# First feed-forward: combine weights spread between the up products; mixed-head attention: the values' mixing in four parts, another order in its first pair

## The chip, the cores and the metric

The kernel runs on one core of a Trainium2 chip. Its time is device microseconds of one launch, from three timed runs, beside one execution that the hardware profiler recorded. Engines are named as in the profile: PE is TensorE (PEld its weight loads), DVE VectorE, ACT ScalarE, POOL GpSimd, SP the engine whose queue starts most transfers.

## The reference

A decoder of two layers, six stages, each followed by a residual and a layer norm. `x` is 8 batches of 100 tokens of 256 numbers. The change touches the third and the fourth stage:

```python
def _L0_ffn_ref(x, rW1, rb1, rW2, rb2, We1, be1, We2, be2):      # 4 experts, hidden 1024
    rh = gelu(x @ rW1 + rb1)
    router_probs = softmax(rh @ rW2 + rb2)
    expert_weights, expert_indices = top_k(router_probs, 2)
    combine_w = (one_hot(expert_indices) * expert_weights[..., None]).sum(axis=2)
    for e in range(E):
        h = gelu(xi @ We1[e] + be1[e])
        out = out + (h @ We2[e] + be2[e]) * combine_w[..., e:e + 1]

def _L1_attn_ref(x, w_qkv, w_pre, w_post, w_out, b_out):         # 16 heads of 16
    q, k = apply_rope(q), apply_rope(k)
    dots = einsum('bhij,gh->bgij', q @ k.T * scale, w_pre)
    attn = einsum('bhij,gh->bgij', softmax(dots), w_post)
    return (attn @ v) @ w_out.T + b_out
```

## The kernel before

Each engine has its own instruction stream, written out by hand; within a stream the order is that of the code, and between streams there are only semaphores. The stages are called a0, x0, f0, a1, x1, f1; f0 is the first feed-forward, a1 the mixed-head attention. Numbers that enter a product are split into an upper part in the short float format and a lower one (names ending in H and L), and a product is three matmuls: upper by upper, upper by lower, lower by upper (`mm3`).

In f0, TensorE first projects the router (8 groups into 8 PSUM banks), then takes the logits (32 small matmuls, L1801), then for each of four experts 16 up products and 4 outputs. The up product m (`hidden`) covers 128 of the 1024 hidden numbers for 400 of the 800 tokens: two halves of three matmuls of 400 columns, into PSUM bank m mod 4. ScalarE takes it through Gelu into `h` and copies it to its upper part `hH` (`upper`), VectorE subtracts to get `hL` (`lower`). Gelu of product m waits until `hL` of product m - 4 is done, because `h` has four buffers; product m waits for Gelu of m - 4. An output (`outputs`) is 24 matmuls of 400 columns over eight of the hidden tiles; the second pair of outputs of an expert waits for all 16 `hL`. VectorE multiplies each by the combine weights `cwb` and adds up.

The combine weights come from a chain of small operations on VectorE with an Exp on ScalarE in the middle. TensorE turns them (8 transposes, L1842), VectorE copies them to `cwtH` and `cwtL`, and TensorE spreads each expert's row over 128 partitions by 16 matmuls with a selection matrix (L1850) into banks 4 to 7, four at a time; the copies to `cwb` free the banks. In the kernel before, all this stands behind the 16th up product of the first expert, and ScalarE makes the copies (L874). GpSimd splits the weights: per expert a cast of `w1` (128x2048, L533) and a subtraction (L535), the same for `w2`; `w1` of the next expert is split as soon as the 16th up product has read the old one.

In a1 the work goes over four pairs of batches, (i, 0) and (i, 1). DVE makes `t`, rotations of queries and keys (`rotate`); GpSimd adds them to `qr` and `kr` (`rotated`). VectorE multiplies `kr` by the 16x16 mixing weights into `kg` (`mixed_keys`, 128x3200, both inputs in SBUF); the scores are products with `kg`; then maximum, difference, Exp, sum and reciprocal. GpSimd multiplies by the reciprocal (`probabilities`, L562) and mixes the values into `vp` (`mixed_values`, 100x4096, L555). `attend` on TensorE turns the probabilities and multiplies them by `vp`; it waits for both. The layer norm of a pair (`xn`, L984) stands in VectorE's stream between the work of the next.

Of the kernel before, what the change touches and what calls it, by code (L numbers as in the profile page):

```python
# [21 lines left out]
XH, XD = 16, 16  # L22
# [36 lines left out]
def build(nc, xT, xtok_in, ctxT, mask, wa0, wx0, wa1, wx1, rw1, be2, we1, we2, wf1, cols_in, rows_in, out, LAYERS=6):  # L59
# [4 lines left out]
    with ctx:  # L64
# [290 lines left out]
        def _(g):  # L355
# [71 lines left out]
            for l in order:  # L427
# [97 lines left out]
                if l == "f0":  # L525

                    nc.gpsimd.tensor_copy(f0["sel"][:], ident[0:F0_E, 0:F0_E].unsqueeze(2).broadcast_to([F0_E, F0_E, P])).then_inc(sem("f0_sel"), 1)
                    for e in range(F0_E):
                        for k, (w, used) in enumerate((("w1", (sem("f0_hp"), 16 * e)), ("w2", (sem("f0_yp"), 4 * e)))):
                            g.wait_ge(sem("f0_raw"), 16 * (2 * e + k + 1))  # L530
                            if e:
                                seen(*used)
                            nc.gpsimd.tensor_copy(flat(f0[w + "H"][:]), f0["raw"][:]).then_inc(sem(f"f0_{w}H"), 1)  # L533
                            g.wait_ge(sem(f"f0_{w}H"), e + 1)
                            nc.gpsimd.tensor_tensor(flat(f0[w + "L"][:]), f0["raw"][:], flat(f0[w + "H"][:]).bitcast(F32), ALU.subtract).then_inc(sem(f"f0_{w}"), 1)  # L535
                    for n in range(2):
                        norm_half(l, n)
                if l == "a1":
# [10 lines left out]
                    def mixed_values(i, b):  # L549

                        g.wait_ge(sem("a_v"), PAIRS + i + 1)
                        if not (isinstance(i, int) and i == 0):
                            g.wait_ge(sem("a_op"), A1 + 2 * i + b - 1)
                        w = rows[0:S, ROWS["wpost"]:ROWS["wpost"] + 256].rearrange("p (g h) -> p h g", h=XH)
                        nc.gpsimd.tensor_tensor(  # L555
                            a1["vp"][:, b].rearrange("p h (g d) -> p h g d", g=XH),
                            a1["v"][:, b].rearrange("p (g d) -> p g d", g=XH).unsqueeze(1).broadcast_to([S, XH, XH, XD]),
                            w.unsqueeze(3).broadcast_to([S, XH, XH, XD]), ALU.mult).then_inc(sem("a1_vp"), 1)
# [6 lines left out]
                    def body(before, i, after):  # L565
                        mixed_values(i, 0)
                        probabilities(i, 0)
# [16 lines left out]
                        rotated(after, 1)  # L584
                        if before is not None:
                            norm(l, before)
                            g.wait_ge(sem("a1_res"), 2 * i)
# [33 lines left out]
        def _(act):  # L621
# [51 lines left out]
            for l in order:  # L673
# [176 lines left out]
                if l == "f0":  # L850
# [7 lines left out]
                    act.wait_ge(sem("router_lz"), 1)  # L858
                    nc.scalar.activation(f0["pr"][:], f0["lg"][:], ACT.Exp).then_inc(sem("router_le"), 1)
# [12 lines left out]
                    def spread(k):  # L872
                        act.wait_ge(sem("f0_bp"), 4 if k < 4 else 8)
                        nc.scalar.activation(f0["cwb"][:, k // 2, k % 2], PB[:, 4 + k % 4, 0:400], ACT.Copy).then_inc(sem("f0_cwb"), 1)  # L874

                    for e in range(F0_E):
# [5 lines left out]
                        if e == 0:  # L882
                            for k in range(8):
                                spread(k)
# [75 lines left out]
        def _(dve):  # L960
# [112 lines left out]
            for l in order:  # L1073
# [183 lines left out]
                if l == "f0":  # L1257
# [37 lines left out]
                    for m in range(16):  # L1295
# [5 lines left out]
                                            f0["cwtH"][:].rearrange("e (n q) -> e n q", n=2).bitcast(F32), ALU.subtract).then_inc(sem("f0_cwt"), 1)  # L1301
                    dve.wait_ge(sem("f0_be2raw"), 16)
# [21 lines left out]
                if l == "a1":  # L1324
# [48 lines left out]
                    def body(before, i, after):  # L1373
                        chain = Count(chain_sem, 4, i, CHAIN[l])
                        mixed_keys(i, 1)
                        above_maximum(i, 0, chain)
                        sums(i, 0, chain)
                        if before is not None:
                            outputs(before, 1)
                        if after is not None:  # L1380
# [77 lines left out]
        def _(pe):  # L1458
# [46 lines left out]
            for l in order:  # L1505
# [285 lines left out]
                if l == "f0":  # L1791
# [6 lines left out]
                    pe.wait_ge(sem("f0_rh"), 8)  # L1798
                    for b in range(B):
                        for t in range(4):  # L1800
                            ins = nc.tensor.matmul(PB[0:S, 4, 4 * b:4 * b + 4], f0["rh"][:, t, S * b:S * b + S],  # L1801
                                                   cols[:, COLS["rw2"] + 4 * t:COLS["rw2"] + 4 * t + 4], start=t == 0, stop=t == 3)
                    ins.then_inc(sem("router_lp"), 1)

                    def hidden(m):
                        n, t = m // 8 % 2, m % 8
                        if m >= 4:
                            pe.wait_ge(sem("f0_g"), m - 3)
                        mm3(PB[:, t % 4, 0:400], [tuple(w[:, k, P * t:P * t + P] for w in (f0["w1H"], f0["w1L"])) for k in range(KH)],
# [23 lines left out]

                    for e in range(F0_E):
                        pe.wait_ge(sem("f0_w1"), e + 1)
                        for m in range(16 * e, 16 * e + 16):
                            hidden(m)
                        if e == 0:

                            pe.wait_ge(sem("chain"), CHAIN[l] + 10)  # L1840
                            for b in range(B):
                                ins = nc.tensor.transpose(PB[0:F0_E, 4 + b // 4, S * (b % 4):S * (b % 4) + S], f0["cw"][:, b], ident[0:S, 0:S])  # L1842
                            ins.then_inc(sem("f0_cwtp"), 1)
                            pe.wait_ge(sem("f0_cwt"), 1)
                            pe.wait_ge(sem("f0_sel"), 1)
                            for k in range(8):
                                if k >= 4:
                                    pe.wait_ge(sem("f0_cwb"), k - 3)
                                for half, part in enumerate((f0["cwtH"], f0["cwtL"])):
                                    ins = nc.tensor.matmul(PB[:, 4 + k % 4, 0:400], f0["sel"][:, k // 2], part[:, 400 * (k % 2):400 * (k % 2) + 400],  # L1850
# [228 lines left out]
```

## Time and profile before

| | |
|---|---|
| three timed runs | 979.67, 983.07, 984.38 us; median 983.07 |
| the profiled execution's own time | 981.75 us |
| its span, first to last instruction | 980.0 us |
| mean granted TensorE clock | 0.929 of full speed |
| TensorE busy | 826.0 us, 84% |
| VectorE, ScalarE, GpSimd busy | 580.1, 395.6, 384.0 us |
| chain that ended last | TensorE 61%, VectorE 17%, issue 8%, ScalarE 5%, GpSimd 5% |

The span is what the profile shows; the execution's own time lies 1.75 us above it. TensorE's clock has two levels, 1.2 and 2.4 GHz, shown as 0.5 and 1.00. Busy time of a matmul is modelled, so the pace is read from the starts.

### The profile page before, as it was taken

How to read it: one execution, taken by the hardware profiler on the slowest of the kernel's cores; microseconds unless marked ns; L12 is line 12 of the kernel's file. 1: busy time of each engine (PE TensorE's matmuls, PEld its weight loads, DVE VectorE, ACT ScalarE, POOL GpSimd, SP SyncE). 2: the span in 40 equal slices, each digit the busy share in tenths (PEclk: the TensorE clock that was granted, in tenths of full speed). 3: DMA queues.
4: the chain of work that ended last, by engine and by line, in shares of the span. 5: the costliest groups of instructions: out<-in, count | busy, mean ns of one | idle time of the engine just before them, and what ended most of it. 6: DMA issues, size and time to landing. Idle time of an engine off the chain costs nothing.

```text
span 980.0 us, 17067 instructions
## 1 busy us (share of the span) xinstructions
PE 826.0 (84%) x6496; PEld 733.5 (75%) x6496; DVE 580.1 (59%) x1126; ACT 395.6 (40%) x701; POOL 384.0 (39%) x237
## 2 busy tenths in 40 slices
PE   3989679999959699999686989878799989679994
PEld 3878568777849689999565867767677777579993
DVE  4686454546621615777667765673664556347886
ACT  3454346665533616236111221322476656313331
POOL 2633233555325204422045585974312332133340
PEclk9997979999977979999887999998999999969997
DMA  6201442342213101210010000010434221021111
GB/s 219 51 0 37 110 111 74 91 111 74 73 35 108 45 24 44 81 49 1 1 38 1 1 1 0 1 60 11 131 101 124 76 75 52 1 65 49 48 32 34
DMA packets 33144, 54.81 MB, mean 56 GB/s; under 512 B 8764, under 2 KB 25948, under 8 KB 31952
## 3 DMA queue, kind: packets, MB, share of 16 engines
q1 hardware_dynamic: 32534, 51.20, 18.3%
q10 hardware_dynamic: 542, 2.68, 0.9%
q8 instruction: 46, 0.75, 0.3%
q14 instruction: 22, 0.18, 0.1%
HBM read 30.34 MB, written 0.82 MB: 32 GB/s over the span
## 4 chain that ended last, share of the span: by engine, by line
PE 61%; DVE 17%; issue 8%; ACT 5%; POOL 5%; DMA 1%; SPq 0%; DVEq 0%; POOLq 0%; ACTq 0%
PE PB L1463 35%; PE PB L1629 4%; PE PB L1904 4%; PE PB L1672 3%; PE PB L1656 3%; PE PB L1657 2%; PE PB L1885 2%; PE PB L1654 2%; DVE kg L1343 1%; DVE xn L984 1%; PE PB L1638 1%; ACT ksH L659 1%; POOL vp L555 1%; POOL cL L419 1%; DVE xmx L1174 1%
## 5 line engine op out<-in xcount | busy, mean ns | idle before, releaser
L1629 PE MATMUL PB<-k,q1b 128*100 128x362 f32 x256 | 90.3, 370 | 17.3 <-DVE xmx L1174 6.1
L770 ACT ACTIVATE xp<-PB 128x800 f32<-128x800 f32 (+1 forms) x96 | 79.9, 832 | 45.4 <-PE PB L1657 43.6
L1174 DVE TENSOR_REDUCE xmx<-PB 100x1 fp32r<-100x361 f32 x128 | 65.5, 529 | 34.1 <-PE PB L1629 33.2
L1275 DVE TENSOR_TENSOR hL<-h,hH 128x400 fp32r<-128x400 f32 x64 | 62.9, 995 | 23.7 <-ACT hH L870 23.7
L1656 PE MATMUL PB<-q1b,k 128*128 128x400 f32 (+1 forms) x192 | 69.1, 360 | 2.8 <-DVE xoL L1194 1.4
L1629 PEld LDWEIGHTS PB<-k,q1b 128*100 128x100 f32 x256 | 42.1, 170 | 36.9 <-DVE xmx L1174 13.4
L555 POOL TENSOR_TENSOR vp<-a1v,rows 100x4096 f32<-100x4096 f32 x8 | 68.4, 8554 | 2.0 <-ACT a1v L899 2.0
L1657 PE MATMUL PB<-q2b,k 128*128 128x400 f32 (+1 forms) x192 | 66.8, 348 | 0.0
L866 ACT ACTIVATE h<-PB,cols 128x400 f32<-128x400 f32 x64 | 38.5, 603 | 64.1 <-PE PB L1463 56.7
L1463 PE MATMUL PB<-xH,slotH 128*128 128x256 f32 (+3 forms) x136 | 42.9, 315 | 25.0 <-DVE xL L1060 13.8
L1904 PE MATMUL PB<-a1pT,vp 100*128 100x100 f32 x512 | 59.0, 276 | 5.1 <-ACT a1pT L908 5.1
L1904 PEld LDWEIGHTS PB<-a1pT,vp 100*128 100x128 f32 x512 | 57.8, 192 | 6.6 <-issue 3.4
L419 POOL TENSOR_TENSOR cL<-craw,cH 128x768 fp32r<-128x768 f32 x16 | 29.2, 1828 | 71.0 <-ACT cH L650 71.0
L390 POOL TENSOR_TENSOR rstd<-veps,mhalf 100x2 f32<-100x2 f32 x16 | 11.4, 711 | 103.9 <-DVE veps L979 103.8
L1171 DVE CUSTOM_DVE_ANT_0 slotH<-PB,pen 100x361 fp32r<-100x361 f32 x64 | 34.1, 533 | 29.0 <-PE PB L1629 28.8
L1885 PE MATMUL PB<-kg,qr 128*100 128x400 f32 x128 | 45.2, 506 | 5.9 <-DVE xL L1028 2.9
L1463 PEld LDWEIGHTS PB<-xH,slotH 128*128 128x128 f32 (+1 forms) x136 | 28.8, 211 | 25.9 <-DVE xL L1060 13.8
L465 POOL TENSOR_TENSOR q2b<-q,quarter 128x1600 fp32r<-128x1600 f32 x16 | 45.6, 2852 | 5.7 <-DMA q<-qs 5.6
L1171 DVE CUSTOM_DVE_ANT_0 slotL<-PB,pen 100x361 fp32r<-100x361 f32 x64 | 34.1, 533 | 21.5 <-PE PB L1629 21.5
L1463 PE MATMUL PB<-hH,w2H 128*128 128x400 f32 x128 | 45.2, 353 | 1.8 <-ACT cwb L874 1.8
L1343 DVE TENSOR_TENSOR kg<-kr,cols 128x3200 f32<-128x3200 f32 x8 | 44.2, 5533 | 2.4 <-POOL kr L546 2.4
L1463 PE MATMUL PB<-xH,w1H 128*128 128x400 f32 x128 | 45.3, 354 | 0.0
(291 smaller groups left out, 2556.8 us busy)
## 6 DMA issues: line engine op xcount, KB each, us to landing
k<-ksH SPq DMA_DIRECT2D x64, 181.0 KB, 3.2
f0raw<-we_dram SPq DMA_DIRECT2D x8, 1024.0 KB, 4.8
craw<-ctxT_dram SPq DMA_DIRECT2D x16, 384.0 KB, 3.5
k<-ksL SPq DMA_DIRECT2D x32, 181.0 KB, 3.2
f1raw<-wf_dram SPq DMA_DIRECT2D x12, 384.0 KB, 3.0
q<-qstH SPq DMA_DIRECT2D x32, 100.0 KB, 2.3
wraw<-wx_dram SPq DMA_DIRECT2D x5, 512.0 KB, 3.5
q<-qs SPq DMA_DIRECT2D x32, 50.0 KB, 2.7
```

Source lines behind the costliest of these rows:

```text
L555: nc.gpsimd.tensor_tensor(a1["vp"][:, b].rearrange("p h (g d) -> p h g d", g=XH), a1["v"][:, b].rearrange("p (g d) -> p g d", g=XH).unsque ...
L770: nc.scalar.activation(xa["p"][0:CHUNK[c], c, 2 * gp:2 * gp + 2].rearrange("p g j q -> p g (j q)"), PB[0:CHUNK[c], bank:bank + 2, 0:2 * ST ...
L1171: ins = nc.vector.tensor_tensor_reduce(xa["masked"][h % 2], sc, xa["pen"][:, s % 3, 0:S2].bitcast(F32), 1.0, -3e38, ALU.add, ALU.max, at)
L1174: ins = nc.vector.tensor_reduce(at, sc, AX.X, ALU.max)
L1275: nc.vector.tensor_tensor(f0["hL"][:, m // 8 % 2, m % 8], f0["h"][:, m % 4], f0["hH"][:, m // 8 % 2, m % 8].bitcast(F32), ALU.subtract).th ...
L1343: nc.vector.tensor_tensor(a1["kg"][:, :, b], a1["kr"][:, :, S * b:S * b + S].unsqueeze(2).broadcast_to([P, KH, XH, S]), w.unsqueeze(3).bro ...
L1463: ins = nc.tensor.matmul(out_, x, y, start=first and n == 0, stop=end and n == len(steps) - 1)
L1629: nc.tensor.matmul(PB[0:S, h % 2, 0:NK], xa["q1b"][s % 3][:, h % 4, h // 4], xa["k2"][s % 3][:, h // 4], start=True, stop=True).then_inc(s ...
L1656: nc.tensor.matmul(PB[0:size, bank, 0:2 * ST], xa["k2"][s % 3][:, gr, kc], xa["q1b"][s % 3][:, :, gr], start=l == "x1", stop=False)
L1657: ins = nc.tensor.matmul(PB[0:size, bank, 0:2 * ST], xa["k3"][s % 3][:, gr, kc], xa["q2b"][s % 2][:, :, gr], start=False, stop=True)
L1885: ins = nc.tensor.matmul(PB[0:S, k, 0:400], a1["qr"][:, t, S * b:S * b + S], a1["kg"][:, t, b, 4 * k:4 * k + 4].rearrange("p h k -> p (h k ...
L1904: ins = nc.tensor.matmul(PB[:, 6, S * t:S * t + S], a1["vp"][:, b, h, P * t:P * t + P], a1["pT"][:, b, S * h:S * h + S], start=h == 0, sto ...
```

## The change

In f0, on TensorE, four up products stand ahead of the router's logits, the turning of the combine weights stands behind the eighth product, the first eight spread matmuls behind the tenth and the other eight behind the thirteenth. On ScalarE, the Exp of the router stands behind the Gelu of the first four products, and the first two copies to `hH` behind the Exp; the copies to `cwb` are gone from it and are made by VectorE, in two groups of four between the subtractions. On GpSimd, each cast of an f0 weight is made in two pieces and each subtraction in four. In a1, GpSimd makes each `vp` in four pieces of four heads; in the first pair it takes the probabilities and `kr` of the next pair ahead of `vp`, and VectorE takes the rotation of the next pair's queries ahead of the sums.

```diff
@@ GpSimd
-                            nc.gpsimd.tensor_copy(flat(f0[w + "H"][:]), f0["raw"][:]).then_inc(sem(f"f0_{w}H"), 1)
+                            for q in range(2):
+                                part = slice(1024 * q, 1024 * q + 1024)
+                                ins = nc.gpsimd.tensor_copy(upper[:, part], f0["raw"][:, part])
+                            ins.then_inc(sem(f"f0_{w}H"), 1)
...
+                            for q in range(4):
+                                part = slice(512 * q, 512 * q + 512)
+                                ins = nc.gpsimd.tensor_tensor(lower[:, part], f0["raw"][:, part], upper[:, part].bitcast(F32), ALU.subtract)
+                            ins.then_inc(sem(f"f0_{w}"), 1)
...
+                        for h in range(0, XH, 4):
+                            ins = nc.gpsimd.tensor_tensor(
+                                a1["vp"][:, b, h:h + 4].rearrange("p h (g d) -> p h g d", g=XH),
...
                     def body(before, i, after):
+                        if before is None:
+                            probabilities(i, 0)
+                            rotated(after, 1)
                         mixed_values(i, 0)
-                        probabilities(i, 0)
+                        if before is not None:
+                            probabilities(i, 0)
@@ ScalarE
+                    for m in range(4):
+                        hidden(m)
+                    act.wait_ge(sem("router_lz"), 1)
+                    nc.scalar.activation(f0["pr"][:], f0["lg"][:], ACT.Exp).then_inc(sem("router_le"), 1)
+                    for m in range(2):
+                        upper(m)
+                    for m in range(4, 16):
+                        hidden(m)
+                        upper(m - 2)
@@ VectorE
+                    def spread(k):
+                        dve.wait_ge(sem("f0_bp"), k + 1 if k < 4 else 8)
+                        nc.vector.tensor_copy(f0["cwb"][:, k // 2, k % 2], PB[:, 4 + k % 4, 0:400]).then_inc(sem("f0_cwb"), 1)
+
-                    for m in range(16):
+                    for m in range(7):
                         lower(m)
                     dve.wait_ge(sem("f0_cwtp"), 1)
...
+                    for m in range(7, 10):
+                        lower(m)
+                    for k in range(4):
+                        spread(k)
+                    for m in range(10, 12):
+                        lower(m)
+                    for k in range(4, 8):
+                        spread(k)
+                    for m in range(12, 16):
+                        lower(m)
...
                         above_maximum(i, 0, chain)
+                        if before is None:
+                            rotate(after, 0)
                         sums(i, 0, chain)
```

TensorE's part is shown by its order. First TensorE in the first expert of f0, before: `rh` is the router's hidden layer, `cw` the combine weights, `xH,w1H` an up product, `hH,w2H` an output.

```order
L1801 MATMUL PB<-cols,rh 100x4 [waits f0_rh]
L1801 MATMUL PB<-cols,rh 100x4 x31
L1463 MATMUL PB<-xH,w1H 128x400 [waits f0_w1]
...
L1842 MATMUL PB<-cols,cw 4x100 [waits chain]
L1842 MATMUL PB<-cols,cw 4x100 x7
L1850 MATMUL PB<-cwtH,sel 128x400 [waits f0_sel,f0_cwt]
...
L1850 MATMUL PB<-cwtH,sel 128x400 [waits f0_cwb]
...
L1463 MATMUL PB<-hH,w2H 128x400 [waits f0_hL,f0_w2,f0_cwb]
```

The same place in the changed kernel:

```order
L1494 MATMUL PB<-xH,w1H 128x400 [waits f0_rh,f0_w1]
...
L1874 MATMUL PB<-cols,rh 100x4 [waits f0_rh]
L1874 MATMUL PB<-cols,rh 100x4 x31
L1494 MATMUL PB<-xH,w1H 128x400 [waits f0_g]
...
L1882 MATMUL PB<-cols,cw 4x100 [waits chain]
L1882 MATMUL PB<-cols,cw 4x100 x7
L1494 MATMUL PB<-xH,w1H 128x400 [waits f0_g]
...
L1864 MATMUL PB<-cwtH,sel 128x400 [waits f0_sel,f0_cwt]
...
L1864 MATMUL PB<-cwtH,sel 128x400 [waits f0_cwb]
...
L1494 MATMUL PB<-hH,w2H 128x400 [waits f0_hL,f0_w2,f0_cwb]
```

The logits moved behind four products and the spread products in between the last eight; the outputs still wait for the copies to `cwb`.

Second, ScalarE behind the router's hidden layer, before: `h` is a Gelu, `hH` a copy to the upper part, `pr` the router's Exp.

```order
L856 ACTIVATE rh<-PB,cols 128x400 [waits f0_rp] x8
L859 ACT_TABLE_LOAD
L859 ACTIVATE pr<-lg 100x32 [waits router_lz]
L866 ACT_TABLE_LOAD
L866 ACTIVATE h<-PB,cols 128x400 [waits f0_hp] x2
```

After:

```order
L869 ACTIVATE rh<-PB,cols 128x400 [waits f0_rp] x8
L877 ACTIVATE h<-PB,cols 128x400 [waits f0_hp] x4
L886 ACT_TABLE_LOAD
L886 ACTIVATE pr<-lg 100x32 [waits router_lz]
L881 ACTIVATE hH<-h 128x400 [waits f0_g] x2
L877 ACT_TABLE_LOAD [waits f0_hL]
L877 ACTIVATE h<-PB,cols 128x400 [waits f0_hp]
```

The second table load now stands behind two copies and behind a wait for the first `hL`.

Third, GpSimd at the start of a1, before:

```order
L546 TENSOR_TENSOR qr<-t 128x400 [waits a1_rot,x]
L546 TENSOR_TENSOR kr<-t 128x400 [waits a1_rot]
L555 TENSOR_TENSOR vp<-a1v,rows 100x4096 [waits a_v]
L562 TENSOR_TENSOR a1z<-a1z,a1rs 100x1600 [waits a_rs]
L546 TENSOR_TENSOR kr<-t 128x400 [waits a1_rot,a1_kg]
```

After:

```order
L553 TENSOR_TENSOR qr<-t 128x400 [waits a1_rot,x]
L553 TENSOR_TENSOR kr<-t 128x400 [waits a1_rot]
L571 TENSOR_TENSOR a1z<-a1z,a1rs 100x1600 [waits a_rs]
L553 TENSOR_TENSOR kr<-t 128x400 [waits a1_rot,a1_kg]
L563 TENSOR_TENSOR vp<-a1v,rows 100x1024 [waits a_v]
L563 TENSOR_TENSOR vp<-a1v,rows 100x1024 x3
```

The mixing of the first values moved behind the probabilities and the next pair's `kr`, and became four instructions.

## Rows read from the trace of the kernel before

**Rows 1.** Chain that ended last, in order of time: start us, us, what.

```profile
304.99 8.73 PE PB L1801 x64
313.72 19.50 PE PB L1463 x96
...
334.29 6.44 DVE hL L1275 x2
...
342.70 3.04 PE PB L1850 x8
...
351.13 120.43 PE PB L1463 x648
```

**Rows 2.** GpSimd's timeline, splits of weights: start us, us, engine, line, operation.

```profile
300.03 4.59 POOL L535 TENSOR_TENSOR w1L<-f0raw,w1H 128x2048 fp32r<-128x2048 f32 x1
...
335.61 4.70 POOL L535 TENSOR_TENSOR w1L<-f0raw,w1H 128x2048 fp32r<-128x2048 f32 x1
...
641.83 1.29 POOL L376 TENSOR_TENSOR slotL<-wraw,slotH 128x512 fp32r<-128x512 f32 x1
```

**Rows 3.** VectorE's timeline, router chain and first outputs of f0.

```profile
314.20 1.85 DVE L1266 TENSOR_TENSOR lg<-lg,s 100x32 f32<-100x32 f32 x1
...
318.54 0.19 DVE L1043 SCALAR_TENSOR_TENSOR cw<-rk,pr 100x32 f32<-100x32 f32 x1
...
357.71 0.57 DVE L1290 TENSOR_TENSOR wraw<-PB,cwb 128x400 f32<-128x400 f32 x1 [11.90 <-PE PB L1463]
362.02 0.57 DVE L1290 TENSOR_TENSOR wraw<-PB,cwb 128x400 f32<-128x400 f32 x1 [3.74 <-PE PB L1463]
366.41 0.57 DVE L1290 TENSOR_TENSOR wraw<-PB,cwb 128x400 f32<-128x400 f32 x1 [3.81 <-PE PB L1463]
```

**Rows 4.** ScalarE's timeline, a table load and two Gelus in a row.

```profile
316.34 1.28 ACT L866 ACT_TABLE_LOAD   x1
...
380.77 0.60 ACT L866 ACTIVATE h<-PB,cols 128x400 f32<-128x400 f32 x1
...
381.67 0.61 ACT L866 ACTIVATE h<-PB,cols 128x400 f32<-128x400 f32 x1
```

**Rows 5.** Windows: length, busy PE, PEld, DVE, ACT, POOL, PEclk, DMA, GB/s.

```profile
351.10:355.50 4.40, 4.37 (x14) 4.33 (x15) 0.00 (x0) 0.00 (x0) 0.00 (x0) 0.54 0.00 0
582.70:590.00 7.30, 5.66 (x19) 2.89 (x19) 4.91 (x4) 1.00 (x3) 7.30 (x2) 1.00 0.00 0
662.50:665.80 3.30, 3.30 (x12) 3.22 (x12) 2.79 (x3) 0.56 (x1) 3.22 (x3) 0.50 0.00 0
```

**Rows 6.** Timelines of a1's first pair; in brackets idle time and its releaser.

```profile
501.16 9.50 POOL L555 TENSOR_TENSOR vp<-a1v,rows 100x4096 f32<-100x4096 f32 x1 [1.37 <-ACT a1v L899]
...
503.24 10.77 DVE L1343 TENSOR_TENSOR kg<-kr,cols 128x3200 f32<-128x3200 f32 x1
...
503.37 2.93 PE L1885 MATMUL PB<-kg,qr 128*100 128x400 f32 x8 [2.92 <-DVE kg L1343]
...
521.79 0.58 PE L1463 MATMUL PB<-xH,slotH 128*128 128x256 f32 x1 [8.52 <-DVE t L1332]
...
525.48 1.03 POOL L546 TENSOR_TENSOR kr<-t 128x400 f32<-128x400 f32 x1 [1.23 <-DVE t L1332]
...
533.29 2.89 PE L1904 MATMUL PB<-a1pT,vp 100*128 100x100 f32 x24 [0.69 <-ACT a1pT L908]
```

**Rows 7.** Timelines of a1 later: GpSimd, VectorE and TensorE.

```profile
583.96 3.97 DVE L1343 TENSOR_TENSOR kg<-kr,cols 128x3200 f32<-128x3200 f32 x1
...
584.54 10.73 POOL L555 TENSOR_TENSOR vp<-a1v,rows 100x4096 f32<-100x4096 f32 x1
...
645.68 7.47 POOL L555 TENSOR_TENSOR vp<-a1v,rows 100x4096 f32<-100x4096 f32 x1
...
645.74 8.18 DVE L984 TENSOR_SCALAR xn<-res,mv,rstd 100x256 f32<-100x256 f32 x2 [0.82 <-POOL rstd L390]
...
661.50 0.36 PE L1463 MATMUL PB<-slotH,a1oH 128*100 128x256 f32 x1 [3.31 <-DVE a1oL L1362]
```

More of the change, by code:

```diff
@@ L870, in upper @@
                         nc.scalar.activation(f0["hH"][:, m // 8 % 2, m % 8], f0["h"][:, m % 4], ACT.Copy).then_inc(sem("f0_h"), 1)
[L872 to L876, printed above, removed]
+                    for m in range(4):
[7 more added lines that the diff above has]
+                        upper(m - 2)
+                    for m in range(14, 16):
+                        upper(m)
+                    for e in range(1, F0_E):
                         for m in range(16 * e, 16 * e + 16):
@@ L1379, in body @@
                             outputs(before, 1)
-                        if after is not None:
+                        if before is not None and after is not None:
                             rotate(after, 0)
@@ L1832, in back @@
                             ins.then_inc(sem("f0_back"), 1)
-                    for e in range(F0_E):
[L1835 to L1850, printed above, removed]
-                                                           start=half == 0, stop=half == 1)
-                                ins.then_inc(sem("f0_bp"), 1)
-                            pe.wait_ge(sem("f0_cwb"), 8)
@@ new lines, in spread @@
+                    def spread(k):
+                        if k >= 4:
+                            pe.wait_ge(sem("f0_cwb"), k - 3)
+                        for half, part in enumerate((f0["cwtH"], f0["cwtL"])):
+                            ins = nc.tensor.matmul(PB[:, 4 + k % 4, 0:400], f0["sel"][:, k // 2], part[:, 400 * (k % 2):400 * (k % 2) + 400],
+                                                   start=half == 0, stop=half == 1)
+                        ins.then_inc(sem("f0_bp"), 1)
+                    pe.wait_ge(sem("f0_w1"), 1)
@@ new lines, in _ @@
+                    for m in range(4, 8):
+                        hidden(m)
+                    pe.wait_ge(sem("chain"), CHAIN[l] + 10)
+                    for b in range(B):
+                        ins = nc.tensor.transpose(PB[0:F0_E, 4 + b // 4, S * (b % 4):S * (b % 4) + S], f0["cw"][:, b], ident[0:S, 0:S])
+                    ins.then_inc(sem("f0_cwtp"), 1)
+                    for m in range(8, 10):
+                        hidden(m)
+                    pe.wait_ge(sem("f0_cwt"), 1)
+                    pe.wait_ge(sem("f0_sel"), 1)
@@ new lines, in _ @@
+                    for k in range(4):
+                        spread(k)
+                    for m in range(10, 13):
+                        hidden(m)
+                    for k in range(4, 8):
+                        spread(k)
+                    for m in range(13, 16):
+                        hidden(m)
+                    pe.wait_ge(sem("f0_cwb"), 8)
+                    for e in range(F0_E):
+                        if e:
+                            pe.wait_ge(sem("f0_w1"), e + 1)
+                            for m in range(16 * e, 16 * e + 16):
+                                hidden(m)
```

32 lines of the change are left out of this document (15 added, 17 removed).

## The prediction

> **What bounds the kernel now.** I read the chain of work that ended last, in order of time, first, then the four engines' timelines around its two places where TensorE is not the link. In the first feed-forward the chain is TensorE itself: from 351.13 on, 648 matmuls follow one another without a break [rows 1], so whatever moves that start moves the end of the kernel by as much. Ahead of it lies a stretch in which TensorE waits. The sixteen up products of the first expert end at 333.2 (313.72 and 19.50). Then two `hL` subtractions on VectorE take 6.44 us, though a multiply of the same 128x400 takes 0.57 [rows 3]; the turned combine weights come 2.0 us later, and the spread products of 342.70 and their copies on ScalarE last until 351.13 [rows 1]. The 6.44 us are no work: GpSimd's 4.70 us subtraction of `w1L` starts at 335.61 [rows 2], and VectorE's subtraction, which also reads two tiles of SBUF, ends only when it does. The mixed-head attention shows the same twice: `kg(0,1)`, about 3.5 us of work, takes 10.77 us beside `vp` [rows 6], and two `xn`, of 256 columns each, take 8.18 us beside another `vp` [rows 7].
>
> **The change, part by part.** Up product m is six matmuls of 400 columns. At the full clock 24 of them take 4.39 us (366.41 less 362.02) [rows 3], so a product is 1.10 us. Times below stand on the scale of the trace of before.
>
> *Weights in parts.* The cast of the first w1 ends at 300.0 as before, plus some 0.2 for a second piece; four subtractions of 512 columns at 1.29 stand for one of 4.59 [rows 2]: w1 is ready at 305.4 instead of 304.6. Now that matters, since product 0 no longer waits behind the logits: TensorE pauses about 1 us after the router's projection. For the later experts the longer split (0.8 us) and the load behind it in SP's queue are covered by 17.6 us of products or outputs.
>
> *Four products ahead of the logits.* Products 0 to 3 run 305.4 to 309.8. The logits take 8.73 [rows 1]: 318.5. They leave the clock low, as now: sixteen products took 19.50 instead of 17.6, so 1.9 are lost behind them [rows 1]. I keep that loss: products 4 to 7 end at 324.8 (4.4 and 1.9), the turning of the weights (estimated at 0.8) at 325.6, products 8 and 9 at 327.8.
>
> *The other side.* From the logits' end (313.72) to the combine weights (318.73) VectorE and ScalarE now take 5.0 us, of which 1.65 is the subtraction at 314.20 waiting for GpSimd [rows 3]; GpSimd lets go of w2 at 316.05 now and, with both tensors in parts, about 317.5, so 3.35 remain: 321.9. If that cover of 1 us were gone, one part of 1.29 would be added. Then `hL` 0 (0.6), and behind its semaphore the table load of Gelu (1.28 [rows 4]), as the order on ScalarE shows: 323.8. ScalarE works products off at 0.90 each (381.67 less 380.77) [rows 4]: `hH` 6 stands behind Gelu 8 and ends at 328.4, `hL` 6 at 329.0, the two turned-weight tiles (2.0, as between 340.7 and 342.70) at 331.0. TensorE idles from 327.8 to 331.0, 3.2 us.
>
> *Spread between products.* A TensorE gap of 3.31 us [rows 7] was followed by 3.3 us at half clock [rows 5], so I take the first eight spread products at their present 3.04 [rows 1] and 0.3 more for the product behind them: 334.0, products 10 to 12 until 337.6. Copies on VectorE: nearest row is the `tensor_tensor` from PSUM of the same 128x400, 0.57 [rows 3]; a copy reads less, so 0.5 to 0.57, and I take 0.57. They read PSUM, so GpSimd does not hold them. `hL` 9 ends 1.75 after product 11, at 338.3; the first copy frees a bank at 338.9, the second eight spread products follow the copies to 340.9, products 13 to 15 end at 344.2. `hL` 11 waits for product 13 and ends at 343.7, and four more copies end at 346.0. So the outputs start at 346.0 instead of 351.13: **5.1**. They now begin at half clock [rows 5]: the first 24 matmuls took 6.58 (357.71 less 351.13) instead of 4.39 [rows 1, 3]. After the change the last gap is 1.8 us, and a gap of that size (the 1.6 us of 582.70 to 590.00 in which TensorE is not busy) left the clock at 1.00 [rows 5], so **2.2** more come back. Together 7.3; without any half clock 8.8; with half clock through the second eight and into the outputs 3.
>
> *First pair of the mixed-head attention.* `kg(0,1)` no longer waits for `vp`; the scores that start at 503.37 end near 508.9. From the end of `kg(0,1)` (514.0) to the end of `kr(1)` (526.5) is 12.5 us now, 1.23 of them idle [rows 6], so after the change `kr(1)` ends at 508.9 and 11.3: 520.2. VectorE's `t` of the next pair, now ahead of the sums, fit into the wait for the Exp, and the gap of 8.52 before 521.79 closes [rows 6]. But GpSimd's queue now begins with the wait for the sums: behind it stand the probabilities, `kr(1)` (for which VectorE's `kg(1,0)` waits) and `vp(0,0)` (for which TensorE waits). The parts of `vp` are a quarter of 7.47 [rows 7] and some 0.12 each, 8.0 in all, and `kg(1,0)`, released in the same moment, takes its 3.5 after the first part: `vp` ends at 531.7. TensorE reaches the value products 8.5 and 1.9 (no half clock) earlier than 533.29 [rows 6], at 522.9, and waits until 531.7: they start 1.6 earlier and run with the loss of 1.9 of a cold start. I take **0**. Bounds: 2 lost or 3.5 gained (if `vp` runs through ahead of `kg`).
>
> *Values in parts later.* In the middle pairs TensorE has no gap that VectorE's `kg` ends; 0. In the last pair `xn` waits for one part instead of the whole `vp`: the first ends at about 648.1, and if the second part slips in between, the second at 650.4 instead of 653.9. All of VectorE behind it comes 3.4 earlier, `a1oL` then waits for ScalarE's `a1oH`, and TensorE's gap of 3.31 before 661.50 [rows 7] ends near 659.7: **1.8**. With a gap of 1.5 the half clock behind it (3.3 us [rows 5]) should not come, which halves that work: **1.8** more at most. GpSimd's own `vp` ends 1.3 later and is needed 8 us later.
>
> Does a waiting VectorE instruction get in between two parts? `kg` waited from 583.96 and took 3.97, while the `vp` behind GpSimd's previous instruction took 10.73 instead of 7.47 [rows 7]: it got in. The Trainium skill, "SBUF — State Buffer", section "Who interferes with whom", says that the engine that issues first holds the shared pair for its whole instruction and the other fully blocks; read against this change, the next part, issued back to back, could take it again. By the row the sum is 10.9; by that reading the last pair gives nothing and the first 3.5, and the sum is 10.8.
>
> **Sum.** 7.3 + 0 + 3.6 = 10.9 off the profiled execution's 981.75: 970.9. The median of the three timed runs is 1.3 above that execution, so I forecast 971.5.
>
> **Rivals.** (1) *The clock.* The gaps between spread and products hold it at half: the first feed-forward gives 3 instead of 7.3, the time is 976. For it: eight spread products at 342.70 took 3.04, twice the full clock's 1.5, and the outputs behind them still began at 0.54 [rows 1, 5]. Against: three real products lie between the two eights. (2) *Everything hides.* No half clock in the first expert (8.8), 3.6 in the last pair, 2 in the first: 967. (3) *The gap only moves.* The turned weights wait for `hL` 6, which waits for Gelu 8; if the table load or the chain behind the logits costs 5 us more than worked out, TensorE's 3.2 us gap becomes 8, nearly today's, and 979 to 983 comes out. Against: nothing on GpSimd runs between 317.5 and product 15. (4) *Slower.* Logits, gap and spread keep the clock low for the whole rest of the expert: 10 products at 0.9 more each, the second eight spread 1.2, the first 48 output matmuls 4.4 more than counted: 14.6, less the 10.9, gives 986. It decides once some 12 products' worth runs at half clock beyond what I count. Against: before, the clock recovered within products 0 to 3 after the logits.
>
> **Chances.** Forecast (967 to 975) 0.58; rival 1 0.16; rival 2 0.12; rival 3 0.08; rival 4 0.06. A measurement of this kernel can tell about 0.5% (4.9 us) from no change: faster is the forecast with rivals 1 and 2, 0.86; same is rival 3, 0.08; slower 0.06. The range leaves out half of rival 2's far end, rival 3's upper part and rival 4: 965 to 979.
>
> **What would show it.** Right: in the profile after, logits near 310 to 318; a TensorE gap near 3 us ahead of the first spread product; outputs starting 4 to 6 us earlier than 351; `hL` nowhere above 2 us; `kg(0,1)` at 3.5; a new gap of 8 to 10 us ahead of the first value products; the gap at 661.5 halved. Wrong: half clock in the products behind the spread, `xn` still at 8 us, or `vp(0,0)` so late that the first pair loses more than 2 us.

## The result, and the profile after

The changed kernel takes 977.16 us (median of 14 runs, 970.73 to 986.91), the kernel before beside it on the same chip 983.37 (14 runs, 978.03 to 984.53). The ratio is 0.994, 95% interval 0.991 to 0.997: faster by 0.6%, where 1.2% was forecast. The time lies in the range of 965 to 979; the step is about half of the one worked out. The profiled execution takes 980.8 us, its span is 978.9 (980.0 before), so the two profiles alone differ by 1.1. The ratios, here and in the experiments, leave out runs over 1.5% above the fastest of their kernel (one each of the changed kernel, e4_warm_gap, e5_late_both at 1571 us and e9_mixed, and one of the kernel before at 1363 us), while the medians are of all runs.

The starts of a few TensorE instructions cut both spans into stages, and with them every later kernel's. The columns: *f0* runs from the router's first matmul to the attention's first projection; *first* from there to the scores of (1,0), the second pair's first; *middle* from there to the scores of (3,0); *last* from there to the first matmul of the next layer. "Forecast" is the prediction's own terms.

| us | f0 | first | middle | last |
|---|---|---|---|---|
| before | 195.94 | 52.84 | 82.64 | 57.99 |
| after | 190.82 | 59.52 | 84.76 | 53.75 |
| difference | -5.12 | +6.68 | +2.12 | -4.24 |
| forecast | -7.3 | 0 | 0 | -3.6 |

What lies ahead of f0 (+0.62) and behind the last stage (-1.16) makes up the rest of the spans' -1.1.

The first feed-forward in the chain of waits of the changed kernel, to be held against [rows 1] (start, length, what):

```profile
310.21 7.56 PE PB L1874 x64
317.77 7.21 PE PB L1494 x24
...
330.42 3.01 PE PB L1864 x8
333.43 4.18 PE PB L1494 x12
...
339.80 2.66 PE PB L1864 x8
342.46 2.31 PE PB L1494 x6
...
346.43 1.94 DVE cwb L1312 x4
348.37 0.04 issue
348.41 11.76 PE PB L1494 x63
```

The logits (L1874), the products 4 to 7 behind them and the first group of spreads (L1864) stand where the prediction put them to within a microsecond, until 333.4. From there it is late: products 10 and 11 take 4.18 us for twelve matmuls, nearly twice the full clock's, and the outputs start at 348.41 instead of 346.0 (0.62 of this lies ahead of f0). The windows of the same stretch show why (length, busy time of PE, PEld, DVE, ACT, POOL, then the granted clock):

```profile
330.40:338.00 7.60, 7.58 (x24) 7.04 (x25) 1.02 (x2) 1.39 (x3) 0.00 (x0) 0.55 0.00 0
338.00:340.80 2.80, 1.68 (x9) 0.97 (x7) 2.11 (x5) 1.67 (x4) 0.00 (x0) 0.98 0.00 0
340.80:346.50 5.70, 5.70 (x17) 5.20 (x17) 1.52 (x4) 1.02 (x2) 0.00 (x0) 0.50 0.01 3
```

The attention's first pair, on GpSimd's, VectorE's and TensorE's timelines of the changed kernel, against [rows 6]:

```profile
512.16 2.86 POOL L571 TENSOR_TENSOR a1z<-a1z,a1rs 100x1600 f32<-100x1600 f32 x1 [16.72 <-DVE a1rs L1387]
514.98 1.03 POOL L553 TENSOR_TENSOR kr<-t 128x400 f32<-128x400 f32 x1
515.97 7.22 POOL L563 TENSOR_TENSOR vp<-a1v,rows 100x1024 f32<-100x1024 f32 x2
...
516.05 5.29 DVE L1372 TENSOR_TENSOR kg<-kr,cols 128x3200 f32<-128x3200 f32 x1 [3.06 <-POOL kr L553]
...
527.17 3.10 PE L1952 MATMUL PB<-a1pT,vp 100*128 100x100 f32 x13 [9.31 <-POOL vp L563]
```

GpSimd idles for 16.72 us in front of the probabilities and then has everything to do at once; TensorE waits 9.31 us for the last part of `vp`. What the wait does to the work behind it is in the windows of the changed kernel:

```profile
527.17:534.20 7.03, 7.03 (x33) 7.03 (x34) 1.43 (x2) 0.00 (x0) 7.03 (x5) 0.50 0.01 2
534.20:541.14 6.94, 6.94 (x34) 6.94 (x34) 0.00 (x0) 0.00 (x0) 5.78 (x3) 0.50 0.00 0
541.14:546.00 4.86, 4.86 (x22) 4.30 (x21) 1.28 (x3) 1.78 (x4) 1.48 (x1) 0.55 0.00 0
546.00:551.00 5.00, 5.00 (x20) 2.61 (x19) 4.15 (x2) 0.00 (x0) 5.00 (x2) 1.00 0.00 0
```

and in those of the kernel before, at its gap of 8.52 us and at its value products:

```profile
521.79:526.50 4.71, 4.71 (x16) 3.64 (x17) 1.48 (x3) 0.00 (x0) 3.48 (x3) 0.57 0.00 0
533.29:540.60 7.31, 7.31 (x65) 7.31 (x66) 3.46 (x3) 1.54 (x1) 7.31 (x2) 1.00 0.01 2
```

Before, the projections stood behind the gap; the clock was low for some 5 us of them, and the value products ran at 1.00. After, the value products stand behind the gap, and all 64 run at 0.50 although TensorE is busy without a break: 13.97 us instead of 7.36. The page's row of the value products shows the same 6.6 us, since eight groups at 7.36 would be 58.9:

```profile
L1952 PE MATMUL PB<-a1pT,vp 100*128 100x100 f32 x512 | 65.6, 294 | 13.7 <-POOL vp L563 9.3
```

The last pair, VectorE and TensorE, against [rows 7]:

```profile
650.04 4.12 DVE L999 TENSOR_SCALAR xn<-res,mv,rstd 100x256 f32<-100x256 f32 x2 [0.82 <-POOL rstd L390]
...
662.96 0.36 PE L1494 MATMUL PB<-slotH,a1oH 128*100 128x256 f32 x1 [0.49 <-DVE a1oL L1391]
```

The two `xn` take 4.12 us instead of 8.18, TensorE's gap 0.49 instead of 3.31.

### The profile page after: what moved, and what is told of

Its sections match the earlier page's. It is cut to its first block, busy times and chain, and to the rows that moved or that the text cites. A ratio compares the mean times of both kernels' runs of the same rounds, so it can differ in the third digit from the quotient of the medians.

```text
span 978.9 us, 17124 instructions
## 1 busy us (share of the span) xinstructions
PE 836.2 (85%) x6496; PEld 742.4 (76%) x6496; DVE 562.0 (57%) x1134; ACT 395.7 (40%) x693; POOL 402.2 (41%) x293
## 4 chain that ended last, share of the span: by engine, by line
PE 65%; DVE 14%; issue 7%; ACT 6%; POOL 6%; DMA 1%; SPq 0%; DVEq 0%; POOLq 0%; ACTq 0%
PE PB L1494 36%; PE PB L1952 5%; PE PB L1660 4%; PE PB L1933 4%; PE PB L1703 4%; PE PB L1687 3%; PE PB L1688 3%; POOL vp L563 3%; PE PB L1685 2%; PE PB L1669 1%; ACT ksH L672 1%; DVE xmx L1189 1%; PE PB L1874 1%; DVE xL L1043 1%; PE PB L1511 1%
## 5 line engine op out<-in xcount | busy, mean ns | idle before, releaser
L563 POOL TENSOR_TENSOR vp<-a1v,rows 100x1024 f32<-100x1024 f32 x32 | 76.3, 2414 | 4.5 <-ACT a1v L914 4.5
L1952 PE MATMUL PB<-a1pT,vp 100*128 100x100 f32 x512 | 65.6, 294 | 13.7 <-POOL vp L563 9.3
L1952 PEld LDWEIGHTS PB<-a1pT,vp 100*128 100x128 f32 x512 | 64.3, 209 | 15.3 <-POOL vp L563 9.5
L1290 DVE TENSOR_TENSOR hL<-h,hH 128x400 fp32r<-128x400 f32 x64 | 49.8, 800 | 33.9 <-ACT hH L881 33.8
L1494 PE MATMUL PB<-xH,w1H 128*128 128x400 f32 x128 | 47.8, 374 | 0.0
L1494 PE MATMUL PB<-xL,w1H 128*128 128x400 f32 x128 | 46.7, 365 | 0.0
L1494 PE MATMUL PB<-xH,w1L 128*128 128x400 f32 x128 | 46.7, 364 | 0.0
```

The source lines that it names most:

```text
L563: ins = nc.gpsimd.tensor_tensor(a1["vp"][:, b, h:h + 4].rearrange("p h (g d) -> p h g d", g=XH), a1["v"][:, b].rearrange("p (g d) -> p g d ...
L1290: nc.vector.tensor_tensor(f0["hL"][:, m // 8 % 2, m % 8], f0["h"][:, m % 4], f0["hH"][:, m // 8 % 2, m % 8].bitcast(F32), ALU.subtract).th ...
L1494: ins = nc.tensor.matmul(out_, x, y, start=first and n == 0, stop=end and n == len(steps) - 1)
L1952: ins = nc.tensor.matmul(PB[:, 6, S * t:S * t + S], a1["vp"][:, b, h, P * t:P * t + P], a1["pT"][:, b, S * h:S * h + S], start=h == 0, sto ...
```

## The experiments

The theory: the first feed-forward and the last pair give what was forecast, and the first pair takes most of it back, because a gap now stands in front of work that does not bring the clock back. The rivals: the feed-forward's own clock is what failed; the value products are slow for another reason; the shift between the stages is chance. All kernels by the same stages:

| us | f0 | first | middle | last | time, ratio to before (95%) |
|---|---|---|---|---|---|
| e1_f0_only | 188.67 | 53.30 | 82.69 | 57.93 | 977.3, 0.994 (0.992 to 0.997) |
| e2_a1_only | 195.97 | 59.41 | 83.21 | 60.38 | 986.8, 1.003 (1.001 to 1.006) |
| e3_vp_first | 189.00 | 44.10 | 82.82 | 53.77 | 963.3, 0.982 (0.979 to 0.984) |
| e4_warm_gap | 188.89 | 51.28 | 92.17 | 53.75 | 978.4, 0.994 (0.991 to 0.997) |
| e5_late_both | 184.10 | 44.85 | 84.45 | 53.78 | 959.0, 0.973 (0.970 to 0.977) |
| e6_parts_only | 189.90 | 48.81 | 84.48 | 53.76 | 967.5, 0.985 (0.979 to 0.990) |
| e7_rotate_only | 190.21 | 47.47 | 81.98 | 57.98 | 972.5, 0.990 (0.986 to 0.993) |
| e8_warm_after | 189.46 | 56.68 | 84.60 | 53.75 | 978.3, one run |
| e9_mixed | 183.62 | 44.68 | 82.02 | 53.76 | 961.3, 0.977 (0.972 to 0.981) |
| e10_weights_whole | 178.98 | 43.68 | 82.80 | 53.75 | 955.9, 0.973 (0.970 to 0.977) |

The stages are those of each kernel's one profiled execution; the times are medians of its timed runs.

**One half at a time.** e1 takes the attention's part back:

```diff
 def body(before, i, after):
-    if before is None:
-        probabilities(i, 0)
-        rotated(after, 1)
     mixed_values(i, 0)          # whole again, not in parts
-    if before is not None:
-        probabilities(i, 0)
+    probabilities(i, 0)
...
-    if before is None:
-        rotate(after, 0)
     sums(i, 0, chain)
```

> Only the first feed-forward's part of the change; the mixed-head attention is as before. Theory (the missing half of the gain was lost again in the attention's first pair, where TensorE waits 9.3 us and then runs the value products at half clock): the feed-forward alone keeps its 4.5 us and loses nothing, so about 978.5 against 983.4, with the attention's first pair taking 52.8 us from its first projection to the next pair's scores as before. Rival (the feed-forward's clock lost the gain, and the attention gave what was measured): 983.

Measured 977.3 against 982.4: 5.1 faster, and the first pair at 53.3. e2 makes the same edit the other way round on the kernel before.

> Only the attention's part of the change; the first feed-forward is as before. Theory: the first pair takes 59.7 us instead of 52.8 (6.9 lost), the middle pairs lose 1.9, the last pair gains 4.2, so the kernel is slower than before by about 4 to 5: 988. Rival (the attention's part gains its last pair's 4.2 and the first pair's loss is an accident of how the feed-forward's end was shifted): 979 to 980.

Measured 986.8 against 982.4, slower by 0.1 to 0.6%. The first pair takes 59.41 us here too, behind the same wait of 9.3 us, so its loss does not hang on the feed-forward and is hardly chance. By the ratios the halves are -5.5 and +3.2 us, together -2.3, and the whole is -5.9; each of the three has an interval of some 2.6 us on either side, so the difference of 3.6 is none that can be told. In this profile the last stage is 2.4 us slower than before, with its value products at half clock once more, and not 4.2 faster. There TensorE had waited only 0.69 us ahead of them, as in the kernel before, and the clock fell while they ran, so a long wait is not the only thing that comes before half clock. Windows of e2, the first 1.1 us of these value products and what follows:

```profile
672.70:673.80 1.10, 1.07 (x10) 1.10 (x10) 0.00 (x0) 0.00 (x0) 0.00 (x0) 1.00 0.00 0
673.80:685.70 11.90, 11.87 (x57) 11.62 (x55) 0.00 (x0) 0.00 (x0) 0.00 (x0) 0.50 0.00 0
```

**GpSimd's order back, the rest kept.**

```diff
 def body(before, i, after):
+    mixed_values(i, 0)
+    probabilities(i, 0)
     if before is None:
-        probabilities(i, 0)
         rotated(after, 1)
-    mixed_values(i, 0)
-    if before is not None:
-        probabilities(i, 0)
```

> The changed kernel, but GpSimd takes the first pair's value mixing ahead of the probabilities again, in the 16.7 us that it idles there; the other order of VectorE and the four parts stay. Theory: no wait of 9.3 us behind the value mixing, so the value products start at about 518 instead of 527 and at full clock (7.4 us instead of 14.0), and the first pair takes 44 to 47 us instead of 59.7; total 962 to 966. Rival 1 (the wait only moves: the parts hold back VectorE's mixed keys as they did before the change, and TensorE waits for the probabilities): 972 to 977. Rival 2 (the value products are slow for another reason than the wait ahead of them): they still take 14 us and the total is 968 to 970.

Measured 963.3, and the first pair 44.10 us: the theory's numbers. TensorE's timeline of this kernel, and its window behind:

```profile
515.16 1.11 PE L1950 MATMUL PB<-a1pT,vp 100*128 100x100 f32 x8 [0.69 <-ACT a1pT L921]
```

```profile
515.16:522.30 7.14, 7.14 (x65) 7.14 (x65) 5.61 (x3) 1.46 (x1) 7.14 (x4) 1.00 0.01 2
```

No wait for `vp`, and the value products at full clock with GpSimd busy throughout.

**The gap filled with work that nobody reads.**

```diff
     ins.then_inc(sem("a1_pTp"), 1)
+if isinstance(i, int) and i == 0 and b == 0:
+    for u in range(12):
+        mm3(PB[:, 7, 0:NQ], weights(l, "q", D, 0, P), xs(1, NQ))
 pe.wait_ge(sem("a1_vp"), 2 * i + b + 1)
```

> The changed kernel, with 72 matmuls of 128x256 added whose result nobody reads, in the 9.3 us in which TensorE waits for the first pair's value mixing. Nothing else is changed, and GpSimd is as busy during the value products as without them (12.8 of 14.0 us). Theory: they keep the clock at 1.00, so the value products take 7.4 us instead of 14.0 and the next scores 5.6 too: 8 us less, about 969. Rival (the value products are slowed by GpSimd's traffic on the same memory and not by the clock): they still take 14 us, and the time is 977.

Half of the theory held. The windows of this kernel, of the added matmuls, of the first value products and of the second:

```profile
520.20:528.80 8.60, 8.60 (x75) 8.60 (x73) 7.27 (x3) 2.02 (x3) 8.60 (x4) 1.00 0.01 2
529.83:537.00 7.17, 7.17 (x65) 7.17 (x65) 1.36 (x2) 0.00 (x0) 7.17 (x5) 1.00 0.00 0
548.71:556.00 7.29, 7.29 (x34) 7.29 (x35) 2.07 (x2) 1.38 (x1) 7.29 (x4) 0.50 0.00 0
```

With the clock held, the same value products take 7.17 us beside a GpSimd that is busy all the time: the rival of memory traffic is out, and the scores of (1,0) come 8.2 us earlier in the stage. But the time did not fall: in this profile, whose execution was the slowest of the twelve timed runs (983.1), the middle stage is 7.4 us longer. GpSimd works without a break from the probabilities on, TensorE waits 1.33 us for the next ones, and now the second group of value products runs at 0.50 (two of the twelve, 967.4 and 969.2, are where the theory had put the time; no trace shows one of them). In this profile, then, the GpSimd that begins 16.7 us late costs in more than one place; that its lateness also put the second group at half clock is argued and not shown. Filling the first gap does not bring the time back in most runs.

**Work that brings the clock back, behind the gap.**

```diff
 pe.wait_ge(sem("a1_pT"), 8 * i + 4 * b + 4)
+if isinstance(i, int) and i == 0 and b == 0:
+    for u in range(4):
+        mm3(PB[:, 7, 0:NQ], weights(l, "q", D, 0, P), xs(1, NQ))
 for t in range(KH):
```

> The changed kernel, with 24 matmuls of 128x256 added whose result nobody reads, behind TensorE's wait of 9.3 us and ahead of the first pair's value products: the wait stays, and TensorE comes out of it at half clock as in the changed kernel. Theory (the value products, 100x100 each, did not bring the clock back in 14 us, where the projections before the change did within 5 us): the added matmuls take about 5 us at half clock, then the value products take 7.2 to 7.4 us instead of 14.0, so the next pair's scores start 1 to 3 us earlier although useless work was added. Rival (the clock comes back after a time and not by a kind of work, or the value products are slow in themselves there): the value products still take 12 to 14 us and the scores start 3 to 5 us later.

The windows of e8's one run: of the gap, of the 24 added matmuls, and of the value products:

```profile
513.00:522.33 9.33, 0.02 (x2) 0.01 (x1) 7.69 (x4) 2.09 (x3) 9.33 (x5) 0.71 0.00 0
522.33:527.45 5.12, 5.12 (x25) 5.12 (x25) 1.43 (x2) 0.00 (x0) 5.12 (x4) 0.52 0.01 3
527.45:534.51 7.06, 7.06 (x66) 7.06 (x65) 0.00 (x0) 0.00 (x0) 7.06 (x4) 1.00 0.00 0
```

5.12 us of useless matmuls buy back 6.9 us of the value products, and the first pair is 2.84 us shorter with them than without. The Trainium skill, "TensorE: Matmul & The Clock Gate", section "Part 1: The HAM clock gate", says that "the default state is throttled, and activity releases the throttle". By these rows it rose behind the added 128x256 matmuls, as the sentence has it, and did not in 14 us of value products one after another; where the two differ, the measured rows decide.

**Which part of the attention's edit helped.** e6 is e1 with the value mixing in its four parts, e7 is e1 (whole mixing) with the earlier rotation:

```diff
+if before is None:
+    rotate(after, 0)
 sums(i, 0, chain)
```

> The changed first feed-forward, and in the attention the value mixing in four parts alone: GpSimd's and VectorE's orders are as before. Theory (the first pair's gap came from the whole value mixing holding back VectorE's mixed keys, 10.8 us instead of 4 to 5): the keys end about 5 us earlier, TensorE's wait falls from 8.5 to about 3 us, the next pair's scores start 46 to 48 us after the attention's first projection instead of 53; with the last pair's 4.2 us the total is 967 to 970. Rival (VectorE can't get in between the parts, so only the earlier rotation helped in the third experiment): 53 us, total 973.

> The changed first feed-forward, and in the attention VectorE's earlier rotation alone: the value mixing is whole and GpSimd's order is as before. Theory: the rotation waits no more for the probabilities' sums (1.6 us of wait, 1.8 and 0.3 us of work), so TensorE's wait of 8.5 us falls by 3.7, and the next pair's scores start at 48 to 50 us instead of 53; nothing is gained in the last pair; total 973 to 974. Rival (the sums then come later, GpSimd's probabilities with them, and the wait only moves): 53 us, total 977.

Both theories held in the main: first pairs of 48.81 and 47.47 us (e6 0.8 above its expected range, e7 half a microsecond better than its own), times of 967.5 and 972.5. TensorE's gap of 8.52 us [rows 6] became 3.64 and 3.19, from TensorE's timelines of e6 and of e7:

```profile
508.09 0.58 PE L1488 MATMUL PB<-xH,slotH 128*128 128x256 f32 x1 [3.64 <-DVE t L1357]
```

```profile
511.75 0.58 PE L1488 MATMUL PB<-xH,slotH 128*128 128x256 f32 x1 [3.19 <-DVE t L1355]
```

and `kg(0,1)`, from VectorE's timelines, takes 5.29 us beside a `vp` in parts and 10.74 beside a whole one:

```profile
494.42 5.29 DVE L1368 TENSOR_TENSOR kg<-kr,cols 128x3200 f32<-128x3200 f32 x1
```

```profile
496.88 10.74 DVE L1366 TENSOR_TENSOR kg<-kr,cols 128x3200 f32<-128x3200 f32 x1
```

Neither edit needed GpSimd's new order.

**The first feed-forward's clock.** e5 keeps e3's order and moves three more products ahead of the spread:

```diff
-for m in range(8, 10):
+for m in range(8, 13):
     hidden(m)
 pe.wait_ge(sem("f0_cwt"), 1)
...
-for m in range(10, 13):
+for m in range(13, 15):
     hidden(m)
```

> The third experiment's kernel (GpSimd mixes the first pair's values ahead of the probabilities), and in the first feed-forward's first expert three more up products (10 to 12) stand ahead of the first four spreads, and two (13 and 14) between the fours, so that TensorE has work while VectorE makes the weights' lower half. Theory: the gap of 2.5 to 3.1 us ahead of the first spread goes, and with it most of the half clock behind it (8 us at half clock were seen there); the outputs start at 46 to 48 us after the router's first matmul instead of 51 to 54, and the total is 957 to 961 against 963 for the third experiment. Rival (the spreads themselves, which contract over 4 rows, lower the clock wherever they stand): the gap goes but products 13 to 15 run at half clock, the outputs start at 49 to 50, total 961 to 963.

The gap ahead of the first spread is 0.81 us and the outputs start 45.35 us after the router's first matmul (51.47 in e3, 53.97 in the changed kernel's profile), a little better than expected. Yet the clock fell all the same, behind the spread, with TensorE busy (window of e5):

```profile
332.90:341.90 9.00, 9.00 (x28) 7.64 (x27) 5.24 (x12) 3.41 (x8) 1.25 (x2) 0.52 0.01 2
```

e9 puts products between pairs of spreads, with VectorE's copies and subtractions in the same order (not shown in the cut), and leaves the value mixing whole in the middle pairs:

```diff
-for k in range(4):
+for k in range(8):
     spread(k)
-for m in range(13, 15):
-    hidden(m)
-for k in range(4, 8):
-    spread(k)
-hidden(15)
+    if k in (1, 3, 5):
+        hidden(13 + k // 2)
...
+if isinstance(i, int):      # first and last pair: in parts
     for h in range(0, XH, 4):
```

> The fifth experiment's kernel with two edits in different stages. In the first feed-forward the eight spreads stand in pairs between the products (12, two spreads, 13, two, 14, two, 15, two) instead of in two fours; in the attention the value mixing is in four parts in the first and last pair alone, and whole in the two middle pairs. Theory: of the half clock behind the spreads (about 9 us in the fifth experiment) at least half goes if products stand between them, so the outputs start at 43 to 44 us after the router's first matmul instead of 45.4; the middle pairs (from the second pair's first scores to the fourth's) take 82 to 83 us instead of 84.5; total 954 to 957. Rival (any spread lowers the clock, whatever stands beside it, and the middle pairs' loss was chance): 45 to 47 us, 84.5 us, total 959 to 961.

The clock is 1.00 from 330 to 338 in its windows, with all eight spreads in there, so the rival, by which spreads lower it wherever they stand, is out. The gain was given back: TensorE waits 2.11 us for the last copies, and the outputs begin at half clock.

```profile
330.00:338.00 8.00, 7.78 (x36) 5.68 (x34) 5.10 (x11) 5.07 (x11) 0.97 (x1) 1.00 0.01 2
339.89:343.00 3.11, 3.11 (x10) 3.08 (x11) 3.11 (x3) 0.00 (x0) 3.11 (x3) 0.54 0.00 0
```

So the outputs start at 44.86, not at 43 to 44, and the time is no better than e5's. The middle pairs, with whole values, take 82.02 us, as expected.

e10 undoes the parts of the feed-forward's weights, on e5:

```diff
-for q in range(2):
-    part = slice(1024 * q, 1024 * q + 1024)
-    ins = nc.gpsimd.tensor_copy(upper[:, part], f0["raw"][:, part])
+ins = nc.gpsimd.tensor_copy(upper, f0["raw"][:])
...
-for q in range(4):
-    part = slice(512 * q, 512 * q + 512)
-    ins = nc.gpsimd.tensor_tensor(lower[:, part], f0["raw"][:, part], upper[:, part].bitcast(F32), ALU.subtract)
+ins = nc.gpsimd.tensor_tensor(lower, f0["raw"][:], upper.bitcast(F32), ALU.subtract)
```

> The fifth experiment's kernel with the feed-forward's weight halves made whole again (one copy and one subtraction of 2048 columns each instead of two and four parts). Theory (the parts keep GpSimd's time and nothing waits for it, as the gap ahead of the outputs comes from the spread): no change, 957 to 961. Rival (the parts let VectorE in between, so that its lower halves are done earlier while w2 is split under the first expert): the hL row's mean of 0.80 us goes back to 1.00 us and the outputs start 1 to 3 us later, total 960 to 963.

Measured 955.9 (954.0 to 956.5), the same ratio as e5: the weights' parts bring nothing that this measurement, with an interval of 3.4 us on either side, can tell. The mean of an `hL` does go back to 1.00 us, as the rival said, but the outputs start no later, at 42.14, though the clock differs between these two profiles as well, so that this start alone says little. In this profile the stretch that ran at 0.52 in e5 runs at full clock, though TensorE's order there is the same:

```profile
330.86:338.72 7.86, 7.05 (x34) 5.91 (x34) 6.45 (x14) 4.74 (x10) 0.65 (x1) 1.00 0.01 2
338.72:343.00 4.28, 4.28 (x23) 4.28 (x24) 4.28 (x2) 1.10 (x3) 4.20 (x2) 1.00 0.00 0
```

Whether the clock falls behind a short gap and a spread is thus not settled by the order alone; what decides it stays open. e5, e9 and e10 are faster than the kernel before by 2.3 to 2.7%, and so, by the ratios, than the changed one by 1.7 to 2.1%.

## Why the prediction was wrong, step by step

- **The first feed-forward, 7.3: right, at the upper end, but not in its clock.** Six other traces with the same code (e1, e3, e4, e6, e7, e8) show 5.7 to 7.3, mean 6.6; the profile of the changed kernel, with its half clock from 330 on, 5.1. In those six the outputs start 51.1 to 53.1 us after the router's first matmul, mean 52.1, where the prediction puts them at 52.2 (346.0 less 293.82). Yet half clock in the products behind the spread, one of the prediction's own signs of being wrong, stands in all seven traces: 3.3 us of it in e8 (the window below), 6.7 to 10.2 in one stretch with the spreads themselves in e1, e3, e4, e6 and e7, and the changed kernel's windows above. So rival 1's clock came, at half of rival 1's price of 4.3 or less. On the scale of the trace before (0.62 less) the first product starts at 305.1, the logits end at 317.2 and products 4 to 7 at 324.4, for 305.4, 318.5 and 324.8. No `hL` takes longer than 1.7 us.

```profile
329.30:332.60 3.30, 3.30 (x11) 3.27 (x11) 0.00 (x0) 0.93 (x2) 0.00 (x0) 0.50 0.00 0
```

- **The weights' parts, covered by other work:** nothing speaks against it (e10 against e5), within that interval of 3.4 us.
- **The first pair, 0: the step that failed.** Its first half was exact: "they start 1.6 earlier" was measured as 1.62 (43.53 us after the attention's first projection before, 41.91 after), behind a wait of 9.31 that had been put at 8.8. Its second half was the mistake: they "run with the loss of 1.9 of a cold start". That 1.9 had been read behind the logits, where up products of 400 columns follow [rows 1], and was carried over to value products of 100x100. Measured: 6.6 in the value products and 1.7 in what stands between them and the next scores, 8.3 in all; less the 1.62, the stage's +6.68. The bound of "2 lost" was too narrow by 4.7. e3 shows the wait to come from GpSimd's order, and e8 the cause of the loss behind it: the same products, behind the same wait, lose nothing once other work has brought the clock back.
- **The middle pairs, 0: too low** by 2.1 in this profile, and by 0.2 to 2.0 in the other kernels with parts there, e4 aside (82.8 to 84.6, against 82.0 to 82.7 in those with whole values). The traces show what the larger losses are: where 1.8 us or more are lost (the changed kernel, e5, e6, e8), the scores of (2,0), behind a gap of 2.0 to 2.2 us, run at half clock and take 7.2 to 7.3 us instead of 5.6; where 0.6 or less are lost (e2, e3, e10), the same scores behind the same gap run at full clock. What decides between the two stays open. The start of these scores in the changed kernel and in e3:

```profile
586.70:590.00 3.30, 3.30 (x5) 1.57 (x6) 3.30 (x1) 0.00 (x0) 3.30 (x2) 0.52 0.00 0
567.10:570.40 3.30, 3.30 (x10) 1.75 (x11) 3.30 (x1) 0.00 (x0) 3.30 (x2) 1.00 0.00 0
```

- **The last pair, 3.6: right in mechanism,** 4.24, since the gap shrank to 0.49 and not to 1.5, and the clock behind it stayed at 1.00 (0.50 before [rows 5]), as forecast; 4.2 in every trace with parts but e2's. The window behind the gap in the changed kernel:

```profile
662.96:666.30 3.34, 3.34 (x23) 3.18 (x24) 2.45 (x4) 0.90 (x3) 3.26 (x3) 1.00 0.26 106
```

- **VectorE gets in between two parts:** right. `kg(1,0)` started at 516.05, during the first of four parts, and took 5.29 instead of waiting for all four; e6 and e7 show it at `kg(0,1)`. The prediction's reading of the Trainium skill, "SBUF — State Buffer", section "Who interferes with whom", by which the next part could take the shared pair again, did not come true: in these rows VectorE waits for one part only.
- **The sum.** The forecast was -10.9. By the traces f0 gives -6.6, the last pair -4.2, the first pair +6.7 and the middle up to +2.1: -2 to -4; the timed runs say -5.9, with an interval of 2.6 on either side. The profiled execution is 3.6 us above its kernel's median, and what the faster ones save, beyond f0's 1.5, no trace shows. Four of its fourteen runs took 970.7 to 972.4, where the forecast was 971.5; whether the first pair's value products ran at half clock in those, no trace shows either.

## What to carry to other kernels

A gap on TensorE is priced by what stands behind it: ask for each gap that an edit moves which work meets the low clock, and take the loss from a row with that same work. When an engine is given an early wait in a written order (here GpSimd, 16.7 us for the sums), look at what it could have done in that time and who will wait for it afterwards; of three edits in the first pair, the parts and the earlier rotation were worth 4.5 and 5.8 us (e6, e7 against e1), and GpSimd's new order cost 15.4 (the changed kernel against e3). Long GpSimd instructions that share their tiles' memory with VectorE are worth cutting only where somebody waits for VectorE there.

## What the runs showed of the hardware that was not expected

- 64 matmuls of 100x100 with 13.97 us of unbroken TensorE work left the granted clock at 0.50, the lower level of 1.2 GHz; 24 matmuls of 128x256 in 5.12 us were followed by 1.00 (e8), as the projections were before the change (4.71 us at 0.57).
- The same order of matmuls was granted 0.52 for 9 us in e5 and 1.00 in e10; the scores of (2,0), behind a gap of 2.0 to 2.2 us, 0.50 to 0.58 in four traces and 1.00 in four others.
- e10, whose profile shows no half clock behind the spreads, has four runs within 2.5 us, the changed kernel fourteen within 16; four runs are too few to call it steadier, and 25 of the kernel before lie within 7.
